# Decoder layer in float32: another order of the first two attention passes

**Trace summary.** One profiled execution on the slowest core, in us unless ns is written; L12 is line 12 of the kernel. 1 busy time (PEld: TensorE's weight loads), 2 busy tenths in 40 slices (PEclk: granted clock), 3 DMA queues, 4 the chain that ended last, 5 costly groups with the idle time before them and its releaser, 6 DMA issues.

```text
span 1224.8 us, 24764 instructions
## 1 busy us (share of the span) xinstructions
PE 1191.7 (97%) x9952; PEld 1000.1 (82%) x9952; DVE 835.3 (68%) x1389; ACT 574.1 (47%) x1010; POOL 647.1 (53%) x610
## 2 busy tenths in 40 slices
PE   7899999999999999999999999999999999999995
PEld 6788888888888888888888888888888888778774
DVE  5756766676656565766567666756566666999994
ACT  4444344444444444444444444444444444547774
POOL 5855743364546454464336444645455534238886
PEclk9999999999999999999999999999999999999998
DMA  6100010000100110001001010001001000201211
GB/s 237 54 2 1 9 65 20 1 33 3 53 1 1 35 52 1 1 35 53 1 1 36 1 52 1 1 36 53 1 1 35 1 1 1 83 28 55 70 49 52
DMA packets 12929, 37.18 MB, mean 30 GB/s; under 512 B 2784, under 2 KB 3424, under 8 KB 10896
## 3 DMA queue, kind: packets, MB, share of 16 engines
q1 hardware_dynamic: 12816, 35.61, 8.5%
HBM read 31.41 MB, written 4.19 MB: 29 GB/s over the span
## 4 chain that ended last, share of the span: by engine, by line
PE 83%; DVE 10%; issue 4%; POOL 1%; ACT 1%; DMA 0%; SPq 0%; DVEq 0%; POOLq 0%; ACTq 0%
PE ps L341 14%; PE ps L342 14%; PE ps L343 14%; PE ps L374 9%; PE ps L376 8%; PE ps L375 8%; PE ps L388 5%; PE ps L364 3%; PE ps L365 2%; PE ps L351 2%; DVE prob L951 1%; PE ps L432 1%; DVE row_max L947 1%; PE ps L331 1%; DVE resid L994 1%
## 5 line engine op out<-in xcount | busy, mean ns | idle before, releaser
L1337 POOL TENSOR_TENSOR swapped<-swapped,const 128x512 f32<-128x512 f32 x160 | 207.7, 1298 | 344.7 <-ACT swapped L673 340.9
L673 ACT ACTIVATE swapped<-ps 64x512 f32<-64x512 f32 x320 | 189.7, 593 | 380.5 <-PE ps L343 377.9
L341 PE MATMUL ps<-x_high,w_high 128*128 128x512 f32 x768 | 303.1, 395 | 2.8 <-DVE x_low L886 1.4
L342 PE MATMUL ps<-x_low,w_high 128*128 128x512 f32 x768 | 299.9, 391 | 0.0
L343 PE MATMUL ps<-x_high,w_low 128*128 128x512 f32 x768 | 299.8, 390 | 0.0
L931 DVE TENSOR_TENSOR by_cos<-ps,const 128x512 f32<-128x512 f32 x160 | 110.7, 692 | 245.0 <-ACT swapped L673 183.7
L374 PE MATMUL ps<-wo_high,o_high 128*128 128x512 f32 x512 | 203.9, 398 | 0.5
L376 PE MATMUL ps<-wo_high,o_low 128*128 128x512 f32 x512 | 199.6, 390 | 0.0
L375 PE MATMUL ps<-wo_low,o_high 128*128 128x512 f32 x512 | 199.4, 390 | 0.0
L1345 POOL TENSOR_TENSOR q_rot<-by_cos,swapped 128x512 f32<-128x512 f32 x128 | 167.7, 1310 | 12.1 <-DVE by_cos L931 2.6
L341 PEld LDWEIGHTS ps<-x_high,w_high 128*128 128x128 f32 x768 | 145.0, 189 | 32.7 <-DVE x_low L886 1.8
(11 more groups left out here) (114 smaller groups left out, 1728.4 us busy)
## 6 DMA issues: line engine op xcount, KB each, us to landing
stage<-in_wqkv SPq DMA_DIRECT2D x7, 1536.0 KB, 6.6
stage<-in_wo SPq DMA_DIRECT2D x8, 1024.0 KB, 4.9
ctx_t<-in_ctx SPq DMA_DIRECT2D x16, 256.0 KB, 2.7
out<-final SPq DMA_DIRECT2D x16, 256.0 KB, 2.6
resid<-in_x SPq DMA_DIRECT2D x3, 1024.0 KB, 12.7
stage<-in_wqkv SPq DMA_DIRECT2D x1, 1280.0 KB, 8.5
resid<-in_x SPq DMA_DIRECT2D x4, 256.0 KB, 4.5
raw_w<-in_f_w SPq DMA_DIRECT2D x1, 1024.0 KB
```

Of the source, the lines that this page charges most:

```text
L341: mm(acc, w_high[:, k, cols], x_high[:, k, tok], start=(k == 0), stop=False)
L342: mm(acc, w_high[:, k, cols], x_low[:, k, tok], start=False, stop=False)
L673: return nc.scalar.activation(dst, src, ACT.Copy)
L1337: gp.tensor_tensor(part, part, sin.unsqueeze(1).to_broadcast([P, 8, T]), ALU.mult)\
```

**Old kernel.**

- time, median of 3 runs: 1232.75 us (1228.98 to 1233.21)
- profiled execution: time, span: 1226.57 us, 1224.8 us
- TensorE matmul busy: 1191.7 us (97%)
- VectorE busy: 835.3 us (68%)
- GpSimd busy: 647.1 us (53%)
- ScalarE busy: 574.1 us (47%)
- mean granted clock of TensorE: 0.994

**Reference program.**

```python
q = (x @ Wq).reshape(B, T, H, D).transpose(0, 2, 1, 3)
k = (x @ Wk).reshape(B, T, G, D).transpose(0, 2, 1, 3)
v = (x @ Wv).reshape(B, T, G, D).transpose(0, 2, 1, 3)
q = _apply_rope(q, cos, sin)
k = _apply_rope(k, cos, sin)
qg = q.reshape(B, G, rep, T, D)
scores = jnp.einsum('bgrtd,bgsd->bgrts', qg, k) * D ** (-0.5)
scores = jnp.where(causal, scores, -jnp.inf)
probs = jax.nn.softmax(scores, axis=-1)
out = jnp.einsum('bgrts,bgsd->bgrtd', probs, v)
out = out.transpose(...).reshape(B, T, H * D)
x = _layernorm(x + out @ Wo + bo, axis=-1)
```

**Patch.** V of pass 0 is turned into bank 4 (BANK_TURN) instead of bank 0, behind a wait that x's low parts are done. Pass 1's first projection no longer waits for V's low part. VectorE splits the first Wo one tile later, after the last rotation of pass 0. The softmax of pass 0 is dealt out over pass 1: the masks stay at the end of pass 0, maxima and subtractions stand behind the first cosine product, the exponentials behind the second swap, sums and normalisation behind the third cosine product, and the turns of the probabilities behind tile 4 instead of tile 3. GpSimd adds the output bias one pass later, in passes 1 to 4, ahead of the weight splits, and at the end of a group it makes the last three weight splits only when the softmax's subtractions of that pass are done. The load of the second Wo is issued ahead of the loads that wait for the bias.

```diff
+        def bank_values(n):
+            return BANK_PROJ if n else BANK_TURN
...
 # SyncE
+            load_wo(1)
             sp.wait_ge(biased, TILES)
...
-            load_wo(1)
 # TensorE
             def attention_a(m):
                 if m >= 1:
                     pe.wait_ge(o_low_done, 4 * m)
+                else:
+                    pe.wait_ge(v_low_done, 1)
...
-                    if j == 0 and not first:
+                    if j == 0 and n > 1:
                         pe.wait_ge(v_low_done, n)
...
-                    if j == REP - 1 and not first:
+                    if j == (REP - 1 if n > 1 else REP) and not first:
                         attention_a(m)
...
+                if first:
+                    pe.wait_ge(x_low_done, TILES)
                 for r in range(PAIRS):
-                    last = nc.tensor.transpose(ps[:, BANK_PROJ, r * P:(r + 1) * P],
+                    last = nc.tensor.transpose(ps[:, bank_values(n), r * P:(r + 1) * P],
                                                v_turn[:, r * P:(r + 1) * P], ident)
                 last.then_inc(v_turned, 1)
-                if first:
-                    pe.wait_ge(x_low_done, TILES)
                 score(n, first)
 # ScalarE (v_high is read from bank_values(n))
                     swap(n, c, j)
-                    if j == REP - 1 and not first:
+                    if n == 1 and j == 1:
+                        exponential(0)
+                    if j == (REP - 1 if n > 1 else REP) and not first:
                         turn_high(m, 0)
                         turn_high(m, 1)
...
-                exponential(n)
                 if not first:
+                    exponential(n)
                     mixed_high(m, 3)
 # VectorE (shift is cut in two: mask adds the mask, shift takes maxima and subtracts)
             def add(m, c, r):
                 dve.wait_ge(out_projected, 4 * m + r + 1)
+                if m < CHUNKS:
+                    dve.wait_ge(biased, PAIRS * m + r + 1)
...
                 times_cos(n, c, 0)
+                if n == 1:
+                    shift(0)
...
-                if n == 1:
-                    sums(0)
-                    normalise_probs(0)
                 for j in range(2, ROPE_TILES):
...
                     times_cos(n, c, j)
...
-                    if first and j == REP - 1:
+                    if n == 1 and j == 2:
+                        sums(0)
+                        normalise_probs(0)
+                    if first and j == REP:
+                        dve.wait_ge(rotated, ROPE_TILES)
                         split_wo_high(0, None)
...
-                    if j == REP - 1 and not first:
+                    if j == (REP - 1 if n > 1 else REP) and not first:
                         turn_low(m, 0)
                         turn_low(m, 1)
...
-                shift(n)
+                mask(n)
                 if not first:
-                    if first_group:
-                        dve.wait_ge(biased, n * PAIRS)
+                    shift(n)
                     add(m, mc, 0)
 # GpSimd
+                if 1 <= n <= CHUNKS:
+                    add_bias(n - 1)
                 if c == CHUNKS - 1 and not last_group:
                     for j in range(PROJ_TILES):
+                        if j == 3:
+                            pool.wait_ge(shifted, 2 * (n + 1))
                         split_w_low(g + 1, j)
                 if c == 0:
                     split_wo_low(g)
-                if g == 0:
-                    add_bias(c)
```

More of the change, by code:

```diff
@@ L823, in iteration @@
                         last = copy(v_high[half * T:(half + 1) * T, :, b, :],
-                                    ps[rows, BANK_PROJ, :].rearrange("p (r d) -> p r d", r=PAIRS))
+                                    ps[rows, bank_values(n), :].rearrange("p (r d) -> p r d", r=PAIRS))
                 last.then_inc(v_high_done, 1)
@@ L933, in times_cos, with mask @@
                                 cos.unsqueeze(1).to_broadcast([P, 8, T]), ALU.mult).then_inc(cos_done, 1)
-            def shift(m):
+            def mask(m):
                 for h in range(2):
@@ L943, in shift @@
                                     causal.unsqueeze(1).to_broadcast([P, 8, T]), ALU.add).then_inc(masked, 1)
+            def shift(m):
                 for h in range(2):
@@ L1138, in values_low @@
                     rows = slice(b * T, (b + 1) * T)
-                    last = low(v_low[rows, :, b, :], ps[rows, BANK_PROJ, :].rearrange("p (r d) -> p r d", r=PAIRS),
+                    last = low(v_low[rows, :, b, :], ps[rows, bank_values(n), :].rearrange("p (r d) -> p r d", r=PAIRS),
                                v_high[rows, :, b, :].bitcast(F32))
@@ L1144, in iteration @@
                 m, mc = n - 1, (c - 1) % CHUNKS
-                first_group = g == 0
                 last_chunk = last_group and c == CHUNKS - 1
```

**Estimate beforehand.** TensorE, busy 97% of the span, was taken as the bound. An earlier start of pass 1, less what softmax steps give back, was put at 3 us net, with nothing for group ends: 1229.5 us, range 1225.5 to 1233.

**After the run.** New time over old: 0.9948, so faster.

The changed kernel took 1224.48 us (median of 6 runs, 1221.91 to 1227.52) where the kernel before took 1230.99 us (median of 6, 1228.98 to 1233.21). The ratio is 0.9948, with a 95% interval of 0.9934 to 0.9962: faster by 6.4 us, between 4.7 and 8.1. Beside the kernel before on another occasion the same change gave 0.9953 (0.9939 to 0.9966).

The account below looks back on a forecast made before the run.

Parts of the forecast that it names:

- TensorE doesn't wait for them, so I count nothing: At group ends: halted GpSimd splits shorten the softmax's subtractions, but TensorE doesn't wait for these, so no gain is counted.
- 2 to 3: Start of pass 1: projections begin 2 to 3 us earlier, since they no longer wait for V's split.
- 4.4 us of maxima and subtractions: Pass 1, ahead of the second cosine product: these take up to 4.4 us if GpSimd's rotations slow the subtractions.
- another 1 to 2 us: Pass 1: sums and normalisation stand ahead of the fourth cosine product, which gives back 1 to 2 us.
- the net of 3 us: End of pass 0 to middle of pass 1: earlier start less what softmax steps give back, put at 3 us.
- At most about 6 us can be had: End of pass 0 to middle of pass 1: three waits and a lower clock cap the gain at about 6 us.

**Why the prediction was wrong.**

The prediction was 1229.5 us, a gain of 3 us, all of it between the end of pass 0 and the middle of pass 1, from a kernel measured at 1232.75 us. The changed kernel took 1224.48 us, 6.4 us (4.7 to 8.1) less than the kernel before. The passes are compared by the moment at which TensorE turns V, once in each pass ("V of pass 1"), counted from the last projection matmul of pass 0. The main cause of the gain that the traces show is double: 2.24 us up to V of pass 1, and 2.20 us at six ends of head groups, where GpSimd's weight splits no longer run beside VectorE's subtractions. Less 0.03 us lost in passes 2 to 4, they are 4.41 us of TensorE's time. Of the 5.0 us between forecast and measured time 1.8 us belong to the kernel before, whose median over six runs was 1230.99 us; 1.2 us are what these 4.4 us exceed the forecast by, and about 2 us were found in no stage.

**The step that failed: "TensorE doesn't wait for them, so I count nothing".** At the end of each head group but the last (seven passes of 32) GpSimd splits the next group's weights, and the change halts it until the softmax's subtractions are done. The prediction saw that this would shorten the subtractions, held that TensorE doesn't wait for them, and put the term at nothing. It measured 2.20 us in the whole change and 2.56 us alone. The timelines of VectorE and GpSimd at the end of the second group show the cause, first in the kernel before:

```profile
261.59 0.69 DVE L941 TENSOR_TENSOR prob<-ps,const 128x512 f32<-128x512 f32 x1 [0.24 <-PE ps L388]
262.20 1.27 DVE L947 TENSOR_REDUCE row_max<-prob 128x8 f32<-128x512 f32 x2
263.39 2.64 DVE L951 TENSOR_TENSOR prob<-prob,row_max 128x512 f32<-128x512 f32 x2
265.95 0.68 DVE L994 TENSOR_TENSOR resid<-ps,resid 128x512 f32<-128x512 f32 x1
266.55 0.67 DVE L886 TENSOR_TENSOR o_low<-ps,o_high 128x512 fp32r<-128x512 f32 x1
```

```profile
258.76 6.72 POOL L1325 TENSOR_TENSOR w_low<-stage,w_high 128x512 fp32r<-128x512 f32 x5
```

and TensorE's loads and turns of V beside them:

```profile
258.93 0.60 PE L432 MATMUL ps<-const,v_turn 128*128 128x128 f32 x4
...
267.28 0.19 PEld L374 LDWEIGHTS ps<-wo_high,o_high 128*128 128x128 f32 x1 [0.49 <-DVE o_low L886]
...
291.98 0.60 PE L432 MATMUL ps<-const,v_turn 128*128 128x128 f32 x4
```

then in the changed kernel, VectorE and GpSimd:

```profile
262.21 1.28 DVE L962 TENSOR_TENSOR prob<-prob,row_max 128x512 f32<-128x512 f32 x2
263.41 0.69 DVE L1007 TENSOR_TENSOR resid<-ps,resid 128x512 f32<-128x512 f32 x1
264.05 0.69 DVE L895 TENSOR_TENSOR o_low<-ps,o_high 128x512 fp32r<-128x512 f32 x1
```

```profile
257.58 3.77 POOL L1340 TENSOR_TENSOR w_low<-stage,w_high 128x512 fp32r<-128x512 f32 x3
263.57 2.55 POOL L1340 TENSOR_TENSOR w_low<-stage,w_high 128x512 fp32r<-128x512 f32 x2 [2.23 <-DVE prob L962]
```

Beside five weight splits in a row the two subtractions took 2.64 us, and 1.28 us when GpSimd stood still. Behind them, in VectorE's order, stand an addition to the residual and the low part of the third pair of mixed heads (o_low), and the weight load of the output projection waits for that. The load waited 7 times in the kernel before, for up to 0.5 us, 3.4 us in all, and once in the changed kernel. The wait stands in the rows of the weight loads and hardly in those of the matmuls: from 261 to 268 us the kernel before shows 6.93 us of 7 as matmul time. Yet from V of the pass that ends the group to V of the next it was 33.05 us there (258.93 to 291.98), and 32.69 us in the changed kernel. Matmul busy time hid it: each of these matmuls is shown as 0.39 us long while they start 0.23 us apart, and behind the late load two starts lay 0.45 and 0.34 us apart with hardly a gap in the rows. The Trainium skill (Perfetto Trace Analysis, Identifying the Most-Contended Engine) states that the busy share of matmuls is not a good measure of how close TensorE is to its roofline, the limit that its peak rate sets, and names their pipelining as the reason. This trace agrees: 0.07 us of idle matmul time stand against 0.36 us lost.

Two kernels show it from both sides. The change without the halt needed 884.76 us from pass 4 to pass 31, like the kernel before (884.74), instead of 882.54. The kernel before with the halt alone won 2.56 us over its seven group ends, and its subtractions took 1.28 us. (Its time, 1227.82 us against 1229.21, agrees but does not show the gain by itself: the interval of the ratio is 0.9967 to 1.0006.) In the whole change the first group end wins nothing: there GpSimd adds the output bias, until 131.5 us, just ahead of the splits, and then goes on with the splits, so the subtractions at 131.12 us took 2.62 us in spite of the halt, which stands only ahead of the fourth split:

```profile
131.12 2.62 DVE L962 TENSOR_TENSOR prob<-prob,row_max 128x512 f32<-128x512 f32 x2
```

```profile
126.50 4.99 POOL L1368 TENSOR_TENSOR resid<-resid,blocks 128x512 f32<-128x512 f32 x4
```

**The gain of passes 0 and 1, forecast at 3 us, was 2.24 us.** The mechanism was right. With the Wo split behind the rotation the wait for the last rotated query went, the scores ran in 2.08 instead of 2.99 us, and the first projection of pass 1 started 3.69 us behind the last one of pass 0 instead of 6.39 us: 2.70 us earlier, as forecast ("2 to 3"). The prediction also saw that VectorE's softmax steps would hold up the second cosine product, with 4.4 us of maxima and subtractions (they took 1.27 and 3.14 us) and a wait of TensorE of 1.42 us, where the kernel before had one of 1.36. Sums and normalisation were to give back another 1 to 2 us, and 1.05 us were given back: from the end of that wait to V of pass 1 the changed kernel took 12.16 us and the kernel before 13.84 us with one projection tile of 2.72 us more. TensorE lost it not at the fourth product, as forecast, but behind the normalisation: its weight loads waited 0.4 us for the normalised probabilities and 0.6 us for the low parts of the turned ones. The sum of what was measured is 2.70 us, and 0.6 us for the first matmuls of pass 1, which now run at the full clock, less 1.05 us: 2.24 us. So the terms had their sizes; the net of 3 us needed each of them at its best end, and was 0.8 us too high.

About 1 us of the 2.24 hangs on the clock of TensorE. In the kernel before it was 0.50 from 38.83 to 42.24 us, the lower of its two levels; at 1.00 the first projection of pass 1 could have started 0.36 us sooner, when V's low part was done (40.51 instead of 40.87 us), and its first matmuls would have saved the 0.6 us (an estimate from these rows). Both traces with pass 0 in its old order, of the kernel before and of that kernel with the halt alone, show such a fall, but with one trace each how often it comes is not known.

**The bank of V and the place of the Wo split are each needed for most of this gain.** With V in the old bank, and all else changed, TensorE waited 1.9 us for V's low part and the way from the last projection of pass 0 to V of pass 1 was 27.75 us. With the Wo split in the old place it was 27.44 us. The kernel before had 27.97, the change 25.73. In the kernel before V's low part was done at 40.51 us and the first projection of pass 1 followed the scores at 40.87 us, so there was no wait that the new bank could have removed; and without the new bank the earlier scores only lead to a wait for that low part. With the Wo split alone put back the clock stayed at 1.00, and the first projection started at 40.58 us while V's low part lasted until 41.21 us: there the old bank would have cost 0.6 us more (an estimate). Both of these kernels had the softmax dealt out over pass 1, which gave back the 1.05 us in them too (12.17 us from the wait to V of pass 1 in each). What either move wins with the softmax in its old order was not run.

**The new order of the softmax gave nothing.** With the old order, and all else changed, the way from the last projection of pass 0 to V of pass 1 took 25.67 us. There the subtractions took 1.29 us (GpSimd stood still between 40.0 and 44.8 us), but they stood ahead of the first cosine product and TensorE waited 2.4 us for it, 1.0 us more than in the change; the 1.05 us behind that wait were not lost.

**"At most about 6 us can be had" was too tight a frame.** It counted what TensorE loses between the end of pass 0 and the middle of pass 1. Another 2.6 us lay at the seven group ends, which the halt alone took up in its trace.

**What stays open.** The traces show 4.4 us up to the last attention pass; the times show 6.4 us (4.7 to 8.1) and, on the second occasion, 5.8 us (4.2 to 7.5). Over all listed executions, 38 of the kernel before and 11 of the change, the means are 1229.88 and 1224.74 us, 5.1 us apart. From V of pass 31 to the end the eight traces of this study took between 179.2 and 184.0 us, with no order by kernel: 179.2 before, 183.5 and 183.2 with the change, 180.5 with the change and the old softmax. From 1190 us to the end the granted clock was 0.87 in the trace before and 0.70 in that of the change. So the stage behind the attention varies by as much as the change wins. The interval of the first occasion excludes 4.4 us and that of the second includes it, so whether the earlier end of the attention also moves the median of that stage by a microsecond or two was not settled.

**What to carry to other kernels.**

When TensorE looks full, read the waits of its weight loads too, and compare the length of one repeated pass with its neighbours: here a pass at a group end was 0.36 us longer than the others, seven times over, with almost no idle matmul time to show for it. An engine that is off the critical path can cost time by running at the wrong moment; in the traces, holding back GpSimd's splits until the subtractions of the softmax were done cost TensorE nothing and won 2.2 us in the change and 2.6 us alone. Where two moves remove waits that end at nearly the same time, price them together: taking out either one here lost 2.0 or 1.7 of 2.24 us.

**What the runs showed of the hardware.**

VectorE's subtraction of two tiles in SBUF was slowed by GpSimd's splits beside it, and the reduction ahead of it was not: two subtractions took 2.64 us beside the splits and 1.28 us without, two maxima 1.27 us in both kernels. One by one the subtractions took 0.94 and 1.78 us instead of 0.69, and the fifth split, which started between them, 1.74 us instead of 1.27 to 1.30: the delay goes both ways. The 1.36 us more are about one weight split. The Trainium skill (SBUF — State Buffer, Who interferes with whom) states that a VectorE instruction with two SBUF inputs contends with a GpSimd instruction that reads SBUF, for ports that they share and that are locked for one of them at a time; these numbers agree, and so does the reduction, which it says never contends.

The lower clock behind pass 0 doesn't follow from the waits alone. Both kernels with pass 0 as before had it, behind two waits of 1.1 and 1.3 us: the granted clock was 0.50 from 38.83 to 42.24 us in the kernel before, with scores of 2.99 us, and from 37.22 to 40.63 us with the halt alone, with scores of 3.50 us. The change with the Wo split back had nearly the same two waits, of 1.1 and 1.2 us, and its clock stayed at 1.00, with scores of 2.08 us. What made the difference was not settled, with one trace each.
